# Attention's weighing with V two tiles at a time, with V's sums, K's last tile and SyncE's order rearranged

### What does this kernel compute?

```python
xn = layernorm(x)
# attention: q, k, v are 512 x 512 projections of xn, reshaped to (b, 16, 1024, 32)
mask = (j >= i - 128) & (j < i + 128)
scores = where(mask, q @ k.T, 0.0) * 32 ** -0.5      # outside the band: 0, not -inf
out = softmax(scores) @ v
# mixture of experts: top-1 routing, capacity ceil(1.25 * tokens / 32) = 320 per expert
y = (silu(buf @ w_gate) * (buf @ w_up)) @ w_down
ffn = xn + where(accepted, y[slot] * gate, 0)
result = x + attention(xn) + ffn
```

### What was edited?

`weigh` is called for two tiles in every even step and not at all in odd ones, with a ring of 8 instead of 6 blocks of transposed probabilities (`PR`). `far_sums` multiplies four 128x32 matrices instead of one of 128x128 for each tile of V. The projection of K's last 128 columns, its way through ScalarE and GpSimd and its move go from T = 3 to T = 4, and the duplicate of K from T = 5 to T = 6. On SyncE `late_load` stands at the end of a step, behind `late_store`, instead of ahead of the moves. The second store of each finished tile, to `base_rows`, is gone, and the experts' gather reads the rows from the output. The ring for descriptors of GpSimd's DMAs has 8192 bytes, half of what it had.

```diff
--- before.py
+++ after.py
@@ -50,7 +50,7 @@
     TPQ = QT // P
     NTOK = TOK // P
     XR = 2
-    PR = 6
+    PR = 8
     SR = 8
     LR = 1 + TPQ
     NR = -(-CAP // P)
@@ -66,7 +66,6 @@
     out_rows = out.rearrange("b s e -> (b s) e")
     xn_rows = nc.dram_tensor("xn_rows", [TOK, E], F32, kind="Internal").ap()
     sum_rows = nc.dram_tensor("sum_rows", [TOK, E], F32, kind="Internal").ap()
-    base_rows = nc.dram_tensor("base_rows", [TOK, E], F32, kind="Internal").ap()
     v_rows = nc.dram_tensor("v_rows", [TOK, E], F32, kind="Internal").ap()
     slot_table = nc.dram_tensor("slot_table", [SLOTS, 2], F32, kind="Internal").ap()
 
@@ -243,7 +242,6 @@
         s_late = [sem(f"s_late{i}") for i in range(LR)]
         s_resdone = sem("s_resdone")
         s_store = [sem(f"s_store{i}") for i in range(NT)]
-        s_base = [sem(f"s_base{i}") for i in range(NT)]
 
         s_tabin, s_tabturn, s_token = sem("s_tabin"), sem("s_tabturn"), sem("s_token")
         s_clear = sem("s_clear")
@@ -363,7 +361,10 @@
                 w.wait_ge(s_route, ROUTE * min(q + 1, NQ - 1) + R_LOGIT)
                 w.wait_ge(s_add, 2 * q)
                 for t in range(NT):
-                    m = e.matmul(p_misc[:, 2 * t:2 * t + 2], vn[:, q % 2, t, :], ones2[:], start=True, stop=True)
+                    for g in range(QH):
+                        cols_g = slice(g * D, (g + 1) * D)
+                        m = e.matmul(p_misc[cols_g, 2 * t:2 * t + 2], vn[:, q % 2, t, cols_g], ones2[:],
+                                     start=True, stop=True, skip_group_check=True)
                 m.then_inc(s_vsum, 1)
 
             def far_sums_turn(q):
@@ -401,9 +402,13 @@
                                     prob[:, (s * QH + g) % SR, jj * P:(jj + 1) * P], ident[:])
                 m.then_inc(s_turn, 1)
 
+            def weigh_pair(s):
+                if s < 2 or s > NS or s % 2:
+                    return
+                weigh(s - 2)
+                weigh(s - 1)
+
             def weigh(s):
-                if s < 0 or s >= NS:
-                    return
                 q, T = divmod(s, NT)
                 first, nj = window(T)
                 w.wait_ge(s_v[q % 2], 16 * QH * (q // 2 + 1))
@@ -453,8 +458,10 @@
             def chunk(q, T, n):
                 if q + 1 >= NQ:
                     return
-                if T < 4:
+                if T < 3:
                     project(q + 1, T // 2, 2 * (T % 2) + n)
+                elif T in (3, 4) and n == 0:
+                    project(q + 1, 1, T - 1)
                 elif T in (5, 6) and n == 0:
                     project_v(q + 1, T - 5)
 
@@ -483,7 +490,7 @@
                     scores(s + 1, 2)
                     scores(s + 1, 3)
                 turn_probs(s, 1)
-                weigh(s - 1)
+                weigh_pair(s)
                 if T == 0 and q > 0 or T == 4:
                     far_part(s - 1)
                 if T == 1 and q > 0 or T == 5:
@@ -687,13 +694,15 @@
                     router_exp(q + 1)
                 if T < 4 and ahead:
                     stage_out(q + 1, T // 2, 2 * (T % 2))
+                if T == 4 and ahead:
+                    stage_out(q + 1, 1, 3)
                 if T == 0 and ahead:
                     logits_out(q + 1)
                 if T == 3 and q < NQ:
                     far_rows_out(q)
                 if T == 7 and q + 2 < NQ:
                     x_hi((q + 2) * TPQ + 1)
-                if T < 4 and ahead:
+                if T < 3 and ahead:
                     stage_out(q + 1, T // 2, 2 * (T % 2) + 1)
                 turned(s, 0)
                 if more:
@@ -1211,7 +1220,6 @@
                     if b:
                         for t in range(t0, t0 + 4):
                             w.wait_ge(s_store[t], 16 * b)
-                            w.wait_ge(s_base[t], 16 * b)
                     else:
                         w.wait_ge(s_whi, 3 * KT)
                         w.wait_ge(s_wlo, 3 * KT)
@@ -1234,9 +1242,11 @@
             def step(s):
                 q, T = divmod(s, NT)
                 ahead = q + 1 < NQ
-                if ahead and T < 4:
+                if ahead and T < 3:
                     for f in range(2 * (T % 2), 2 * (T % 2) + 2):
                         stage_split(q + 1, T // 2, f)
+                if ahead and T in (3, 4):
+                    stage_split(q + 1, 1, T - 1)
                 if ahead and T >= 4:
                     copy_q(q + 1, T - 4)
                 if T == 4 and ahead:
@@ -1272,7 +1282,7 @@
                 for r in range(NR):
                     wd = wide_of[r]
                     e.indirect_dma_start(
-                        out=yb[0:wd, x_ % 2, r, :], out_offset=None, in_=base_rows[:, :],
+                        out=yb[0:wd, x_ % 2, r, :], out_offset=None, in_=out_rows[:, :],
                         in_offset=bass.IndirectOffsetOnAxis(ap=token_of[0:wd, r, x_:x_ + 1], axis=0),
                         bounds_check=TOK - 1, oob_is_err=False).then_inc(s_yb[x_ % 2], 16)
 
@@ -1324,7 +1334,6 @@
                 step(s)
             for t in range(NT):
                 w.wait_ge(s_store[t], 16 * B)
-                w.wait_ge(s_base[t], 16 * B)
             gather_base(0)
             for x_ in range(NX):
                 if x_ + 2 < NX:
@@ -1407,7 +1416,6 @@
                 t = tt % NT
                 w.wait_ge(s_resdone, tt + 1)
                 e.dma_start(out_rows[tt * P:(tt + 1) * P, :], ao[:, t, :]).then_inc(s_store[t], 16)
-                e.dma_start(base_rows[tt * P:(tt + 1) * P, :], ao[:, t, :]).then_inc(s_base[t], 16)
 
             def step(s):
                 q, T = divmod(s, NT)
@@ -1415,14 +1423,15 @@
                 if ahead:
                     if T == 2:
                         double(q + 1, 0)
-                    if T == 5:
+                    if T == 6:
                         double(q + 1, 1)
                     if T == 7:
                         fetch_v(q + 1)
-                late_load(s)
                 if ahead:
-                    if T < 4:
+                    if T < 3:
                         move(q + 1, T // 2, T % 2)
+                    if T == 4:
+                        move(q + 1, 1, 1)
                     if T == 6:
                         store_v(q + 1)
                 if T in (6, 7) and q + 2 < NQ:
@@ -1431,6 +1440,7 @@
                     for tt in range((q + 2) * TPQ, (q + 3) * TPQ):
                         load_x(tt)
                 late_store(s)
+                late_load(s)
 
             def load_w(i):
                 x_, which = divmod(i, 3)
@@ -1527,7 +1537,7 @@
     import concourse.bacc as bacc
     from concourse.bass_utils import run_bass_kernel_spmd
 
-    nc = bacc.Bacc("TRN2", target_bir_lowering=False, num_devices=1)
+    nc = bacc.Bacc("TRN2", target_bir_lowering=False, num_devices=1, dynamic_dma_scratch_size=8192)
     arrays, args = {}, []
     for name in _INS:
         a = np.ascontiguousarray(inputs[name])
```

### Where does the old version spend its time?

The page is one execution under the profiler, slowest core; times in us unless marked ns, Lnnn a source line. Parts: engine busy times, 40 slices in busy tenths (PEclk is TensorE's granted clock), DMA queues, the critical chain, the costliest instruction groups (busy, mean ns, idle before and its releaser), DMA issues.

```text
span 2412.5 us, 54870 instructions
## 1 busy us (share of the span) xinstructions
PE 2281.1 (95%) x19764; PEld 2014.2 (83%) x19764; DVE 1608.2 (67%) x4247; ACT 1500.4 (62%) x4302; POOL 1576.8 (65%) x1885
## 2 busy tenths in 40 slices
PE   5999999999999999999999999978999999999998
PEld 4888878888888888888887888857889898989897
DVE  3777767777777767777777787775555555555543
ACT  2677767777777767777776776773444444444442
POOL 6566765676666766676677666626767666666663
PEclk8999999999999999999999999988999999999999
DMA  5545665665575575576566557447656565656561
GB/s 158 121 122 119 188 153 125 162 169 131 140 207 120 126 210 123 123 189 154 123 161 174 131 139 198 109 127 252 221 193 216 177 226 180 210 180 212 184 209 54
DMA packets 359119, 393.05 MB, mean 163 GB/s; under 512 B 170686, under 2 KB 236350, under 8 KB 356800
## 3 DMA queue, kind: packets, MB, share of 16 engines
q1 hardware_dynamic: 336832, 339.30, 51.4%
q0 software_dynamic: 22016, 50.24, 6.2%
HBM read 196.50 MB, written 105.01 MB: 125 GB/s over the span
## 4 chain that ended last, share of the span: by engine, by line
PE 73%; ACT 7%; SPq 5%; DVE 5%; POOL 4%; issue 3%; DMA 3%; POOLq 0%; ACTq 0%; DVEq 0%
PE p_proj L314 14%; PE p_score L541 9%; PE p_turn L541 9%; PE p_turn L400 8%; PE p_proj L563 7%; PE p_proj L324 6%; PE p_score L386 5%; PE p_att L417 4%; ACT prob L660 4%; SPq L1364 4%; PE p_att L563 4%; PE p_misc L366 2%; DVE prob L915 2%; PE p_misc L514 2%; PE p_misc L437 1%
## 5 line engine op out<-in xcount | busy, mean ns | idle before, releaser
L915 DVE CUSTOM_DVE_ANT_0 prob<-p_score,mask 128x384 f32<-128x384 f32 x768 | 581.1, 831 | 193.4 <-PE p_score L386 186.1
L660 ACT ACTIVATE prob<-prob,neg_max 128x384 f32<-128x384 f32 (+1 forms) x1024 | 595.1, 582 | 16.6
L400 PE MATMUL p_turn<-ident,prob 128*128 128x128 f32 x2816 | 440.9, 280 | 34.5 <-ACT prob L660 34.5
L400 PEld LDWEIGHTS p_turn<-ident,prob 128*128 128x128 f32 x2816 | 335.2, 143 | 77.1 <-ACT prob L660 43.5
L314 PE MATMUL p_proj<-xt,wt 128*128 128x256 f32 x3072 | 387.7, 282 | 8.7 <-DVE xt L833 5.7
L314 PEld LDWEIGHTS p_proj<-xt,wt 128*128 128x128 f32 x3072 | 380.0, 190 | 14.7 <-issue 13.5
L674 ACT ACTIVATE probT<-p_turn 128x512 f32<-128x512 f32 x448 | 262.7, 587 | 150.4 <-PE p_turn L400 150.4
L386 PE MATMUL p_score<-ks,qn 96*128 96x384 f32 (+1 forms) x1024 | 310.4, 379 | 35.7 <-DMA ks<-ks 23.4
L1189 POOL CAST stage<-stage 128x256 fp32r<-128x256 f32 x256 | 101.6, 397 | 365.6 <-ACT stage L629 365.1
L1202 POOL CAST qn<-q_land 96x1024 fp32r<-96x1024 f32 x128 | 258.4, 2021 | 0.0
L541 PE MATMUL p_score<-xe,wsplit 128*128 128x320 f32 x1536 | 253.9, 315 | 3.7 <-DVE hid L1032 2.3
(11 more groups left out here) (136 smaller groups left out, 4075.2 us busy)
## 6 DMA issues: line engine op xcount, KB each, us to landing
q_land<-stage SPq DMA_DIRECT2D x512, 64.0 KB, 2.0
ks<-stage SPq DMA_DIRECT2D x512, 64.0 KB, 2.1
wraw<-in_L_ffn_w_gate SPq DMA_DIRECT2D x32, 1024.0 KB, 5.7
wraw<-in_L_ffn_w_up SPq DMA_DIRECT2D x32, 1024.0 KB, 6.7
wraw<-in_L_ffn_w_down SPq DMA_DIRECT2D x32, 1024.0 KB, 5.1
res<-in_L_attn_x SPq DMA_DIRECT2D x64, 256.0 KB, 3.1
sum_rows<-res SPq DMA_DIRECT2D x64, 256.0 KB, 3.1
xn_rows<-xn SPq DMA_DIRECT2D x64, 256.0 KB, 3.1
```

Source lines behind the costliest of these rows:

```text
L400: m = e.transpose(p_turn[:, n % 2, g * P:(g + 1) * P], prob[:, (s * QH + g) % SR, jj * P:(jj + 1) * P], ident[:])
L660: a = e.activation(prob[:, slot, 0:wd], prob[:, slot, 0:wd], ACT.Exp, bias=neg_max[:, par, T, g:g + 1], scale=SCALE, accum_out=row_sum[:, ...
L915: e.tensor_tensor_reduce(prob[:, slot, 0:CH * wd].rearrange("p (t c) -> p c t", c=CH), p_score[:, g % 2, 0:CH * wd].rearrange("p (c t) -> ...
```

### How fast was the old version?

| what | before |
|---|---|
| time, median of 3 (lowest to highest) | 2412.61 us (2411.95 to 2412.8) |
| the profiled execution's own time | 2414.24 us |
| its span | 2412.5 us |
| TensorE busy (matmul / weight load) | 2281.1 us (95%) / 2014.2 us (83%) |
| VectorE, ScalarE, GpSimd busy | 1608.2 (67%), 1500.4 (62%), 1576.8 us (65%) |
| the chain that ended last | PE 73%, ACT 7%, SyncE's queue 5%, DVE 5%, POOL 4%, issue 3%, DMA 3% |

### Did it help?

New time over old: 1.0058, so slower.

| | before | changed |
|---|---|---|
| median of 5 runs | 2412.8 us | 2424.96 us (2422.94 to 2432.61) |
| ratio, 95% interval | | 1.0058 [1.0045, 1.0072] |
| the profiled execution's own time / span | 2414.24 / 2412.5 us | 2422.94 / 2421.2 us |

A forecast was written before the change was run, and what follows sets the result against it. TensorE, nearly always busy in the attention stage, was taken as the bound. 47 + 10 + 14 - 32 - 40 is about zero at worst, 23 us with two thirds of the last two; forecast 2393 us, range 2366 to 2418.

The forecast's parts named there:

- The step that failed: K's duplicate behind each finished batch, one step later on SyncE: waits near 9 us at 7 batch ends, 40 us more.
- another loss: Short odd steps without weighing let masks and exponentials catch TensorE out elsewhere: about 1 us per group, 32 us.
- the discount of a third: Only two thirds of the last two losses, 32 and 40 us, counted, giving 23 us instead of about zero.
- the sum: 47 + 10 + 14 - 32 - 40: about zero at the worst reading, 23 us with two thirds of the last two.
- half the ways into and out of the weighing: Attention stage, weighing in pairs: 256 entries become 128, at 0.37 us each 47 us of TensorE time.
- V's sums: Attention stage, sums in the weighing's column groups: 64 small loads at 1.6 us per group of heads, gain 6 to 15 us.
- the hole at T = 4: K's last projection fills TensorE's wait for exponentials there, at most 33.5 us; a third to a half expected, 11 to 17 us.
- 32 us of waits elsewhere: Odd steps without weighing become short, so TensorE waits for masks and exponentials: about 1 us per group taken back.
- Dropped stores and the half descriptor ring: Second stores of finished tiles and half of GpSimd's descriptor ring removed: should not show in the time.

### Why was the prediction wrong?

The forecast was 2393 us, faster by 0.8%; the kernel became slower by 0.6%, 2424.96 us.

- **The main cause: K's duplicate, one step later on SyncE, waits behind a store that waits for GpSimd.** In each of the 7 groups that follow a finished batch TensorE stood still for 12.9 us instead of 4.5 us until the duplicate had landed, and these groups took 60.6 us instead of 53.2: 52 us lost. With nothing but the duplicate put back from step T = 6 to T = 5 the kernel took 2377.86 us, 47 us less than changed and 1.5% less than before.
- **The step that failed.** The prediction named this wait, put it down to one more residual addition on GpSimd ahead of the duplicate, and gave it 9 us in each of these 7 groups, 40 us more than before; then it counted only two thirds of that and of another loss. It was mis-sized twice. The wait measured 90.4 us in all, 59 us more than the 31.2 us of before; the forecast had looked at 23.4 us and left out 7.8 us put to another releaser at the same instruction. And the discount of a third had no row behind it: measured against what ordinary groups (those not behind a finished batch) gained, these groups lost 9.2 us each, 64 us, where the sum held 27. The sum gives a gain of 23 us, or 2389.6 us; the forecast of 2393 us is some 3 us more than that.
- **Why 9 us was too little.** One addition takes 1.2 us. But ahead of the store of step T = 5 stands all of GpSimd's work of that step, 6.6 us in a row: the copy of Q, the layer norm, the normalisation and the addition. The duplicate left 8.4 us later than before, where a wait of 9 us leaves room for 4.5 us. The load of residual rows, now behind SyncE's eight moves (5 to 7 us of issuing), explains little: GpSimd waited 84 us for these rows instead of 10, but with this load alone put back ahead of the moves the first scores that need K began only 0.8 us sooner and the kernel took 2417 us. The clock was not counted either: it falls to half in the wait. Beside the wait these groups are 2.0 us longer than ordinary ones, against 1.2 us before, so some 0.8 us per group is left for it.
- **The gains came to about what was forecast, but not term by term.** The forecast had 47 us for half the ways into and out of the weighing, 6 to 15 us for V's sums and 11 to 17 us for the hole at T = 4 (TensorE's wait for exponentials there), less 32 us of waits elsewhere: 39 us, or 50 with two thirds of the 32. Ordinary groups became 1.79 us shorter, 54 us over 30 groups. That this is near is in part luck, since the errors of the terms cancel.
- **The weighing in pairs gave less than 47 us.** The idle time of the weight loads on the way in fell from 43.4 to 21.4 us as forecast. But in an ordinary group the weighing took only 0.74 us less of TensorE's time, and the transposes and other products beside it 0.36 us less: together at most 35 us in 32 groups. The Trainium skill, in "TensorEngine Tiling (Array Packing)", section Key Properties, says that a change of tiling mode drains TensorE; the 0.17 us on each way in agree.
- **V's sums were mis-sized, on the other side.** 64 small loads were taken at the weighing's pace, 1.6 us per group of heads. They take 0.74 us instead of 1.95 us in full matrices, and TensorE's busy time in them fell from 60.4 to 23.5 us in the stage, 37 us instead of 6 to 15. The same section of the Trainium skill has different tiles load weights and multiply in parallel; the 0.74 us for 64 agree with that, 12 ns for each where a single load takes 109 ns.
- **The hole at T = 4 closed, and the waits that were taken off came larger.** The wait for exponentials fell from 34.5 to 4.3 us, 30 us where 11 to 17 were forecast. The waits for masked scores rose from 16.2 to 66.2 us on the weight loads: 50 us, where 32 were allowed. The pairs and sums bring them: the matmuls' own wait for masked scores is 3.7 us in the kernel before, 6.0 us with only K's projection, duplicate and SyncE's order changed, and 34.9 us with all but these changed.
- **The parts do not stand alone.** With pairs and sums, but K's projection, duplicate and the order on SyncE as before, the kernel took 2429.5 us, with these K changes alone 2460.9 us: 16 and 48 us slower than before, together 12 us slower. In ordinary groups at the full clock the gains do add, 0.6 and 1.1 us apart and 1.8 us together. But pairs without K's projection at T = 4 leave a hole of 1.27 us there, and in 12 of 23 such groups the granted clock fell (0.93 to 0.97 over the group), a second hole of 1.2 to 1.5 us followed, and they took 50 to 52 us. The prediction had no term for this.
- **Dropped stores and the half descriptor ring** were given nothing. Behind the attention stage that was right: from the last group's router product (T = 0) to the end it is 877.7 us before and 876.4 us after. Inside the stage it is not shown, since the dropped stores stood ahead of K's duplicate on SyncE and were never changed alone.

What stays open: why the clock falls behind a hole of 1.27 us in some groups and not in others, what of the 6.4 us of wait per group that are left with the duplicate at T = 5 could be removed, and what the dropped stores alone do inside the stage. None of these was tried.

### What carries over to other kernels?

A transfer on a queue that runs in order starts no earlier than whatever the instructions ahead of it wait for. So before a transfer is moved by a step, write down what the store or load ahead of it waits for, in the rare steps too: 7 of 30 groups decided here over a gain in the other 23. And a saving that leaves one step short of work needs other work moved there with it: here waits for masked scores took back 50 us, and where a hole stayed, the 12 of 23 groups in which the clock fell took 2.5 to 4.5 us more than before.

### What was not expected of the hardware?

- The mean granted clock was 0.57 and 0.58 in the two stretches of 2 us behind a hole of 1.27 us in a TensorE that was otherwise nearly full, and 1.00 in the next; ordinary groups in which it fell took 50.0 to 51.9 us, against 46.0 to 47.0 us for those in which it did not, with the same hole in both. That was with pairs and sums, but K's projection at T = 3. Behind the wait for K, in the changed kernel, it was 0.50 until some 3 us after TensorE resumed.
- 64 matmuls of 128x32 with 2 columns each and their loads took 0.74 us, 12 ns each, against 25 ns per load in the weighing, where each matrix multiplies 128 columns.
